# A graph kernel: all degree batches moved into the second half of the first convolution, a fourth PSUM bank for the count blocks

**Profile.** How to read it: one execution, slowest core, us unless ns; L and a number is a source line. 1 busy time by engine, 2 the same in 40 slices (tenths; PEclk the granted TensorE clock), 3 DMA queues, 4 the chain that set the end, 5 groups by cost and what they waited for, 6 DMA issues and landing times.

```text
span 5496.8 us, 69466 instructions
## 1 busy us (share of the span) xinstructions
PE 3905.1 (71%) x14157; PEld 1969.7 (36%) x14158; DVE 3282.7 (60%) x8925; ACT 1109.7 (20%) x1906; POOL 2702.2 (49%) x2646
## 2 busy tenths in 40 slices
PE   7006676767757776766776866676667668999997
PEld 3003333333323333333333333333333334444443
DVE  8964555444435666666666466666666666546364
ACT  4000000000002333333333333333333340000000
POOL 0566767666652666666666066666666630000000
PEclk9556666566669989998999989899999889999998
DMA  6011111111115333333333533333333337888885
GB/s 226 4 28 47 46 44 46 47 46 46 46 55 194 118 118 117 121 117 117 120 120 119 219 106 117 116 120 119 117 118 122 116 91 265 296 290 302 292 301 167
DMA packets 415396, 716.67 MB, mean 130 GB/s; under 512 B 97727, under 2 KB 321268, under 8 KB 414747
## 3 DMA queue, kind: packets, MB, share of 16 engines
q1 hardware_dynamic: 330774, 544.92, 29.1%
q0 software_dynamic: 84096, 166.09, 11.5%
q10 hardware_dynamic: 130, 1.20, 0.1%
HBM read 431.85 MB, written 279.93 MB: 129 GB/s over the span
## 4 chain that ended last, share of the span: by engine, by line
PE 43%; issue 21%; DVE 9%; SPq 8%; POOL 7%; another core or an unknown queue 6%; DMA 3%; ACT 3%; DVEq 0%; ACTq 0%; POOLq 0%
PE psum L910 14%; PE psum L958 7%; PE psum L959 7%; PE psum L897 6%; POOL area L582 4%; SPq L460 4%; SPq L461 4%; PE psum L887 4%; PE psum L858 3%; POOL key_list L552 3%; ACT bufE L630 2%; DMA area<-msg_table,visit_src 1%; DMA counts<-bufE 1%; DVE agg_and L1617 1%
## 5 line engine op out<-in xcount | busy, mean ns | idle before, releaser
L582 POOL DMA_INDIRECT area<-msg_table,visit_src x2490 | 2522.5, 1013 | 1540.5 <-issue 603.4
L910 PE MATMUL psum<-area 128*128 128x256 f32 x4980 | 1876.4, 478 | 376.4 <-DMA area<-msg_table,visit_src 135.8
L1617 DVE TENSOR_TENSOR agg_and<-agg_and,psum 128x256 f32 x1245 | 522.8, 420 | 1318.0 <-PE psum L910 670.6
L910 PEld LDWEIGHTS psum<-area 128*128 128x128 f32 x4980 | 1015.3, 232 | 818.2 <-issue 575.6
L630 ACT CAST bufE<-psum 128x512 f16<-128x512 f32 x1507 | 883.2, 586 | 1766.2 <-PE psum L897 714.4
L897 PE MATMUL psum<-bufE,carry 128*128 128x512 f16 x1506 | 638.3, 424 | 789.6 <-issue 473.9
L1587 DVE TENSOR_SCALAR area<-iota,agg_and 128x256 f32<-128x256 f32 x2490 | 883.5, 417 | 15.0 <-ACT agg_and L646 12.6
L958 PE MATMUL psum<-area,edge_area 128*128 128x512 f16 (+1 forms) x1911 | 689.5, 368 | 14.7 <-DVE edge_area L1643 9.5
L897 PEld LDWEIGHTS psum<-bufE,carry 128*128 x1506 | 147.4, 98 | 1516.8 <-issue 1511.6
L959 PE MATMUL psum<-area,edge_area 128*128 128x512 f16 (+1 forms) x1911 | 688.8, 368 | 0.0
L887 PE MATMUL psum<-bufE 128*128 128x512 f16 x1507 | 622.3, 413 | 0.7 <-issue 0.7
(11 more groups left out here) (327 smaller groups left out, 1930.5 us busy)
## 6 DMA issues: line engine op xcount, KB each, us to landing
area<-counts SPq DMA_DIRECT2D x252, 896.0 KB, 4.5
counts<-bufE SPq DMA_DIRECT2D x1507, 128.0 KB
msg_table<-area SPq DMA_DIRECT2D x147, 512.0 KB, 2.6
area<-msg_table,visit_src POOLq DMA_INDIRECT x2490
agg_and<-counts SPq DMA_DIRECT2D x162, 128.0 KB, 4.4
area<-counts SPq DMA_DIRECT2D x21, 224.0 KB, 3.0
bufE<-inv_sqrt SPq DMA_DIRECT2D x2, 1568.0 KB, 11.2
out<-cur SPq DMA_DIRECT2D x12, 256.0 KB
```

The costliest lines, as they stand in the source:

```text
L582: g.indirect_dma_start(out=msg[:, n % MV, :], out_offset=None, in_=msg_table, in_offset=bass.IndirectOffsetOnAxis(ap=visit_src[:, v:v + 1] ...
L910: t.matmul(psum[:, banks[c % len(banks)], at:at + W2], msg[:, n % MV, :], visit_sel[:, n % SV, :], start=v % 2 == 0, stop=v % 2 == 1).then ...
L1617: v.tensor_tensor(to, to, psum[:, banks[c % len(banks)], at:at + W2], ALU.add).then_inc(visit_added, 1)
```

**Old kernel.**

| | before |
|---|---|
| median of three runs | 5502.38 us |
| the profiled execution, its own time | 5498.49 us |
| span of the profiled execution | 5496.8 us |
| mean granted TensorE clock over the span | 0.842 of full speed |
| TensorE matmul busy | 3905.1 us, 71% |
| VectorE busy | 3282.7 us, 60% |
| GpSimd busy | 2702.2 us, 49% |
| ScalarE busy | 1109.7 us, 20% |
| first convolution's visits, from / to | about 405 / 1,622 us |
| second convolution's visits | about 1,760 to 3,030 us |
| third convolution's last visits and blocks | until 4,490 us |

**Task.**

```python
# first network, 3 layers, the first two followed by batch norm and relu
weight = jnp.einsum('rb,bio->rio', comp_l, bases_l)
h = jnp.einsum('ni,rio->nro', x, weight)
msg = h[src, etype]
seg = dst * R + etype
cnt = jax.ops.segment_sum(ones, seg, num_segments=N * R)
agg = jax.ops.segment_sum(msg / jnp.maximum(cnt[seg], 1.0)[:, None], dst, num_segments=N)
x1 = agg + x @ root_l + bias_l
...
x = _layernorm(x + x1)
# second network
h = x @ W_in + b_in
deg = jax.ops.segment_sum(jnp.ones(row.shape[0]), row, num_segments=N)      # row = src
deg_inv_sqrt = jnp.where(deg > 0, jax.lax.rsqrt(jnp.maximum(deg, 1.0)), 0.0)
edge_weight = deg_inv_sqrt[row] * deg_inv_sqrt[col]
acc = cur = h
for _ in range(3):
    cur = jax.ops.segment_sum(cur[col] * edge_weight[:, None], row, num_segments=N)
    acc = acc + cur
x = _layernorm(x + (acc / 4) @ W_out + b_out)
```

**Patch.**

`degree_batch` now places batch n with chunk 100 + n of the first convolution and none with the others. The sum of the degrees is closed after the first convolution's visits, and its root and reciprocal are taken beside the work between the first and the second convolution. So bank 7 is free in the second and third, and the count blocks go round four banks and not three.

```diff
+DEGREES = 100
...
         def degree_batch(k, c):
-            n, rest = divmod(NQ * k + c, 6)
-            return n if rest == 0 and n < EC // DG else None
+            n = c - DEGREES
+            return n if k == 0 and 0 <= n < EC // DG else None
...
 # ScalarE, build
-                    a.copy(kept[:, m % KR, :], psum[:, 4 + m % 3, :]).then_inc(block_kept, 1)
+                    a.copy(kept[:, m % KR, :], psum[:, 4 + m % 4, :]).then_inc(block_kept, 1)
...
             for layer in range(LAYERS):
                 if layer == LAYERS - 1:
-                    act.wait_ge(deg_ready, 1)
-                    a.activation(deg_r, deg_r, ACT.Sqrt).then_inc(root_ready, 1)
                     break
...
                 if layer == 0:
+                    act.wait_ge(deg_ready, 1)
+                    a.activation(deg_r, deg_r, ACT.Sqrt).then_inc(root_ready, 1)
                     act.wait_ge(build_ready, 1)
                 build(layer + 1)
...
 # TensorE, count_block
-                    if m >= 3:
-                        pe.wait_ge(block_kept, m - 2)
-                    t.matmul(psum[:, 4 + m % 3, :], dst_hot[:, m % DR, :], src_hot[:, m % SR, :],
+                    if m >= 4:
+                        pe.wait_ge(block_kept, m - 3)
+                    t.matmul(psum[:, 4 + m % 4, :], dst_hot[:, m % DR, :], src_hot[:, m % SR, :],
                              start=True, stop=False).then_inc(block_summed, 1)
...
                         pe.wait_ge(block_kept, m)
-                        last = t.matmul(psum[:, 4 + m % 3, :], carry16[:, bass.ds(column, 128)], kept[:, (m - 1) % KR, :], start=False, stop=True)
+                        last = t.matmul(psum[:, 4 + m % 4, :], carry16[:, bass.ds(column, 128)], kept[:, (m - 1) % KR, :], start=False, stop=True)
...
             for layer in range(LAYERS):
+                if layer == 1:
+                    pe.wait_ge(deg_ready, 1)
                 visit(layer)
+                if layer == 0:
+                    degree(zeros16[0:EP, 0:NBLK], zeros16[0:EP, 0:128], start=False, stop=True).then_inc(degrees, 1)
...
-            degree(zeros16[0:EP, 0:NBLK], zeros16[0:EP, 0:128], start=False, stop=True).then_inc(degrees, 1)
...
 # VectorE, after the table of the second convolution
                 if layer == 0:
+                    dve.wait_ge(degrees, EC // DG + 1)
+                    link(v.tensor_copy(deg_f, psum[0:NBLK, 7, 0:128]))
+                    v.tensor_scalar(deg_r, deg_f, 1.0, None, ALU.max).then_inc(deg_ready, 1)
                     keep_rows_of_tiles()
+                    dve.wait_ge(root_ready, 1)
+                    link(v.reciprocal(deg_r, deg_r))
+                    v.scalar_tensor_tensor(out=deg_out, in0=deg_f, scalar=0.0, in1=deg_r, op0=ALU.is_gt, op1=ALU.mult).then_inc(deg_done, 1)
```

More of the change, by code:

```diff
@@ L103 @@
 assert N - (NB - 1) * BW <= LASTW and NBLK == HB * HG and EXTRA_END + 2 < NB and NMP <= 1536
-assert LAYERS * NQ // 6 >= EC // DG and NV % 2 == 0 and NVP <= 128 * VB
+assert NQ >= DEGREES + EC // DG and NV % 2 == 0 and NVP <= 128 * VB
 assert EC + DUMMIES <= SORT and N <= NO_DST and BW == 1 << LOW_BITS and NBLK < CELL_STEP
```

**Outcome.** The edit cost 0.70% of the run time.

The changed kernel takes 5538.74 us (median of ten runs), the kernel before 5498.89 us in ten runs beside it: a ratio of 1.0070, 95% interval 1.0056 to 1.0085. The change makes the kernel slower by about 40 us. The forecast was 5475 us, faster.

A forecast was written before the change was run, and what follows sets the result against it. TensorE's order was taken to bound the second and third convolution. The sum was 5502 - 47 (saved there) + 25 (paid in the first) - 5 (its first half) = 5475 us, 8 times in 10 between 5415 and 5535 us.

The forecast's parts named there:

- The saving in the second and third convolution: Second and third convolution: 65 batches leave TensorE's order, about 0.7 us each, about 47 us saved.
- The fourth bank: Count blocks of the second and third convolution: brings nothing, as an earlier carry had already waited for copy m - 2.
- The cost in the first convolution: First convolution: 83 more chunks hold a batch, at 0.3 us net each, 25 us added.
- the relieved first half: First half of the first convolution: rid of 17 batches, it gives back 5 us.
- The standstills of VectorE: First convolution: VectorE stands still for stretches such as 13.95 us and has to catch up; no size of its own.
- The end: At the end: some 3 us of root and reciprocal leave the path and come back between the first two convolutions.
- The strongest way to the other side: First convolution: VectorE and TensorE full, 83 chunks grow 1.05 us each, 87 us against 52 saved: 5537 us; slower, 0.24.

**Why the prediction was wrong.**

The forecast was 5475 us: 47 us saved in the second and third convolution, 25 us paid in the first and 5 us given back there. Measured were 5538.74 against 5498.89 us. In the two traces the first convolution is 47.6 us longer, and that is the slowdown; the second and third together are 3.7 us shorter, and the end is 6.3 us shorter. The main cause is that VectorE's one-hots for the degrees read two operands from SBUF and hold up GpSimd's gathers beside them. A gather that overlaps one lasts 1577 ns in the mean and any other 972 ns; in the first convolution 139 gathers overlap one, and 52 did before. With one of the two operands in PSUM the gathers fell to 946 ns, and the kernel from 1.0070 to 0.9982 of the kernel before.

**The saving in the second and third convolution (forecast 47 us).** I took the 65 batches there as 0.7 us each of TensorE's program order: 1.05 us a batch, less the 0.33 us that TensorE waited ahead of a carry product in the stretch I looked at. Measured: the second convolution got shorter by 3.8 us and the third by none. This is the step that turned the sign, and it failed twice. First, the 1.05 us were read from a batch of the first convolution, at a granted clock of 0.50. In the second and third convolution of the kernel before a batch takes 0.63 us (the median), as at 2234 us, and from 2000 to 2500 us TensorE is idle for 0.52 us in the mean ahead of a carry product (150.0 us, 288 times):

```profile
2234.01 0.63 PE L873 MATMUL psum<-bufD 125*49 125x128 f16 x8
...
L897 PE MATMUL psum<-bufE,carry 128*128 128x512 f16 x288 | 121.8, 423 | 150.0 <-issue 86.9 <-ACT bufE L630 62.8
```

With 0.63 in place of 1.05 us the same sum gives 65 x 0.3 = 20 us. Second, TensorE's order did not set the pace. The stretch I looked at was a smooth one, in which a block takes about 1.33 us; over the whole convolution a block takes 1.73 us. SyncE, which loads an address and issues a store for each of the 1,507 blocks, waited only 13 to 19 us in 1000 us for ScalarE's copy: it was never idle enough for a faster TensorE to matter. With the stores at fixed addresses in both kernels, so that SyncE loads none, the batches were worth 23 us over both convolutions (one trace each), against 3.7 us with the load. So the gain went into a bound that I had not looked for, and more than half of the 47 us was not there even without it.

**The fourth bank (forecast nothing).** The reason was that TensorE had waited for a later copy before it came to this wait, which follows from the order of its waits. The two traces agree with it, as the count blocks keep their pace (1.727 and 1.725 us from copy to copy), but no run tried the bank by itself.

**The cost in the first convolution (forecast 25 us, less 5 us).** The whole convolution grew by 47.6 us, over twice the 20 us of the sum. How that parts between the 100 chunks with a batch each and the rest the traces do not settle: 33.0 us fall to these chunks by one pair of marks and 45.8 us by marks a single add earlier. The term was 0.3 us for each of 83 chunks; it was too small, and the mechanism was not the one I named. I weighed VectorE's 1.77 us a chunk against its idle time and TensorE's 1.05 us against its own, and took GpSimd's gathers as free to keep their length. TensorE did not set the pace: from 1100 to 1500 us it was busy for 241 us, with 285 us before, at a granted clock of 0.73 with 0.62 before. (The one stretch I had read, 1400 to 1500 us with 0.55, has the lowest clock of its neighbours.) What counts is that VectorE's one-hots keep GpSimd from its work. A gather that starts beside one takes 2.27 us and not 0.94 us, 35 take over 2.2 us from 1100 to 1500 us against 4 before, and the mean of a gather rises there from 997 to 1169 ns. With one of the two operands moved to PSUM, the one-hots lasted as long as before, no gather from 1100 to 1500 us took over 1.5 us, and the first convolution took 1210.2 us. With the one-hots cut to one column, and all waits and products left in, it took 1210.8 us and the kernel 0.9989 of the kernel before. So a hundred chunks in a row in which these one-hots hold back the gathers made the slowdown, where before it was one chunk in six. Neither kind of edit was tried on the kernel before. The 5 us for the relieved first half did not show (+6.5 us), in a stretch that scatters by more than that.

The Trainium skill bears on this in "SBUF — State Buffer", section "Who interferes with whom": VectorE and GpSimd share one pair of SBUF ports under an exclusive lock, and an instruction of VectorE with two SBUF inputs contends with a GpSimd instruction that reads SBUF. By the gathers of 2.27 us beside such one-hots and of 0.95 us in the mean where they had one SBUF operand, this case agrees. The same section says that a `tensor_tensor` was not seen to stall a transfer issued by GpSimd, and infers that only the write side matters for that. Here the instructions that stalled the gathers were of this kind, so for gathers through an index in SBUF the measurement decides against it; no run here tried a plain transfer.

**The standstills of VectorE.** I read one (13.95 us) as something VectorE would have to catch up with, and let it be. In the changed kernel they grow to 19 us, and TensorE then stands idle for 11 us, since VectorE may be only two batches, eight visits, ahead. With four buffers for the one-hots they were nearly gone, and the kernel went only from 1.0070 to 1.0045 of the kernel before, with intervals that overlap; the first convolution took 1231.5 us, which is more than half of the way back to 1216.8 us. With eight buffers for gathered rows in place of sixteen their longest fell from 19.9 to 9.9 us and the kernel to 1.0000. With the one-hots cut to one column there were still nine over 8 us, the longest 16.9 us, and the cost was gone. So they seem to cost only in company with the long gathers, and how the cost parts between the two is open.

**The end (forecast 3 us gained and 3 us paid).** From the last add of the third convolution to the end the kernel is 6.3 us shorter, and the stretch between the first two convolutions is no longer than it was (102.6 us in both): VectorE and ScalarE do the root there beside other work.

**The strongest way to the other side** was named as 5537 us, by way of VectorE and TensorE both full in the first convolution. The time came out there, 5538.74 us, but that is luck, for it came by another way: less cost in the first convolution than that (48 us, not 87), and next to no saving in the others (4 us, not 47).

**What to carry to other kernels.**

- Before work is moved out of a stretch, ask of every engine in it, the ones that only issue transfers too, how long it waits for its input. One that waits for next to nothing is to be suspected as the bound, as SyncE was here with 13 to 19 us in 1000, and its busy share does not show it, as register loads and issues are not counted as busy.
- The price of a step is read in the stage where it will be saved: a batch of eight products took TensorE 1.05 us in the first convolution, at a granted clock of 0.50, and 0.63 us in the second.
- While GpSimd issues gathers, count what VectorE reads from SBUF. Two SBUF operands made the mean gather 1169 ns, one in PSUM left it at 946 ns. To move the small constant operand to PSUM took back all that the new place of the work had cost.
- A row of a smooth stretch gives the price of a step only where it is held against the mean of the whole stage, here 1.33 against 1.73 us a block.

**What the runs showed of the hardware that I had not expected.**

- In the first convolution TensorE's signals seem to reach the other engines late while GpSimd gathers without a gap. The trace's record of semaphore updates, which is not complete (87 updates for 101), has for the counter of degree batches an update within 0.05 us of the products' end in 42 cases. In one standstill of the changed kernel, of 19.26 us, the products that VectorE's one-hot waits for end at 1390.49 us, as the profile models their end, and those of the next batch at 1395.43 us. The next update in the record stands at 1409.43 us, 18.9 and 14.0 us later; VectorE's waiting one-hot starts 0.02 us after it. GpSimd had stopped at 1407.5 us. With eight places for gathered rows it stops sooner, and the standstills end sooner too. So the deeper buffer was the worse one for the changed kernel: with eight and not sixteen places for gathered rows it took 0.7% less. What holds the signals back is not settled. In chunks 0 to 99, where no degree one-hots stand in the changed kernel, there are such standstills too (nine over 8 us from 420 to 1000 us); with the operand in PSUM there were twelve there and none over 8 us from 1010 to 1590 us. Why they went there is open.
- With the operand in PSUM the 100 chunks with a batch each were faster (560.2 us) than the 100 without (605.8 us) in the same execution. No run isolated why.
- A second and third convolution with fixed store addresses still has one store in ten that comes over 2.5 us after the last (median 1.33 to 1.36 us). No run isolated what makes these.
